# Sparse attention: exponents moved away from the second counts, scores in one run, blocks by query halves, flag reported without a drain

### What does this kernel compute?

```python
scores = jnp.einsum('bhnd,bhmd->bhnm', q, k) / jnp.sqrt(jnp.float32(hd))
topk_vals = jax.lax.top_k(scores, k_value)[0]          # k_value = N // 2 = 512
threshold = topk_vals[..., -1:]
scores = jnp.where(scores < threshold, jnp.float32(-1000000000.0), scores)
attn = jax.nn.softmax(scores, axis=-1)
out = jnp.einsum('bhnm,bhmd->bhnd', attn, v)
```

### What was edited?

In ScalarE's program no exponent stands beside the second counts: exponents 0 to 7 stand beside the first counts, 8 to 15 beside the third, and the product of a group is copied out in the next iteration, behind its second `second`. TensorE makes scores 2 to 7 in one run, and only then goes on with the blocks from the fourth. The 16 blocks are ordered by halves of the queries (eight key tiles for queries 0 to 511, then eight for the rest), each with its own product. The ring `PR` has eight buffers where it had four. VectorE increments `exact` by a semaphore instruction in place of a drain that increments it.

```diff
--- before.py
+++ after.py
@@ -633,7 +633,7 @@
         aug_parts = sb("aug_parts", [P, HD], BF16)
         augT = [sb(f"augT{i}", [P, HD], BF16) for i in range(3)]
         identb = sb("identb", [P, P], BF16)
-        PRING = 4
+        PRING = 8
         PR = [sb(f"PR{i}", [P, HALF]) for i in range(PRING)]
         oT = two(sb, "oT", [P, HALF])
 
@@ -675,7 +675,6 @@
         LOADS = 8
         AUGS = 4
         BLK = NB * T
-        PAIRS = T
         CNT = 3 * T
         UNROLL = 30
         FIRST = 6
@@ -752,7 +751,7 @@
                     load_a(k + 2, par)
                 if do_c:
                     if steady or k - 3 >= 0:
-                        sp.wait_ge(pv_done, PAIRS * (k - 2))
+                        sp.wait_ge(pv_done, BLK * (k - 2))
                     load_d(k - 1, 1 - par)
                     sp.wait_ge(augT_done, k)
                     rows = qb2[1 - par][ROWS:ROWS + PARTS, :].rearrange("i (t q r) -> i t q r", q=GH, r=HD)
@@ -965,33 +964,33 @@
                 def exponent(j):
                     act.wait_ge(d_done, BLK * g + j + 1)
                     if steady or k > 2 or j >= PRING:
-                        act.wait_ge(pv_done, PAIRS * g + (j - PRING) // 2 + 1)
+                        act.wait_ge(pv_done, BLK * g + j - PRING + 1)
                     nc.scalar.activation(PR[j % PRING][:, :], ps_d[j % DB][:, :], ACT.Exp,
                                          scale=SCALE).then_inc(exp_done, 1)
 
                 def copy_product():
-                    act.wait_ge(pv_done, PAIRS * (g + 1))
-                    if steady or k >= 4:
-                        act.wait_ge(at_stored[par], turn(k, par, -4, 16 * NB) + 16 * NB)
-                    nc.scalar.copy(oT[par][:, :], ps_m[:, :]).then_inc(copied, 1)
+
+                    act.wait_ge(pv_done, BLK * g)
+                    if steady or k >= 5:
+                        act.wait_ge(at_stored[old], turn(k, par, -5, 16 * NB) + 16 * NB)
+                    nc.scalar.copy(oT[old][:, :], ps_m[:, :]).then_inc(copied, 1)
+
 
                 for t in range(T):
                     if do_b:
                         second(t)
-                    if do_d and t >= 4:
-                        exponent(t - 4)
+                    if do_e and t == 1:
+                        copy_product()
                 for t in range(T):
                     if do_a:
                         first(t)
-                    if do_d and t >= 1 and t < 7:
-                        exponent(t + 3)
+                    if do_d:
+                        exponent(t)
                 for t in range(T):
                     if do_b:
                         third(t)
-                    if do_d and t < 6:
-                        exponent(t + 10)
-                    if do_d and t == 6:
-                        copy_product()
+                    if do_d:
+                        exponent(T + t)
 
             run(act, iteration)
 
@@ -1178,7 +1177,7 @@
                                         search(False)
                             dve.drain()
                         dve.drain()
-                    dve.drain().then_inc(exact, 1)
+                    dve.sem_inc(exact, 1)
                 if do_a:
                     for t in range(2, 6):
                         evacuate(t)
@@ -1238,12 +1237,12 @@
 
                 def distance(j):
 
-                    t, nh = j // NB, j % NB
+                    t, nh = j % T, j // T
                     s = slice(nh * HALF, (nh + 1) * HALF)
                     if j == 0:
                         pe.wait_ge(d_loaded[par], turn(k, par, -2, 16 * (LOADS + 1)) + 16 * (LOADS + 1))
                         pe.wait_ge(rows_loaded[par], turn(k, par, -2, 16 * AUGS) + 16 * AUGS)
-                    if j < NB:
+                    if t == 0:
                         pe.wait_ge(m_ready, T * g + T // NB * (nh + 1))
                     if j >= DB:
                         pe.wait_ge(exp_done, BLK * g + j - DB + 1)
@@ -1259,15 +1258,14 @@
                                                 start=False, stop=(i == T // NB - 1))
                     last.then_inc(d_done, 1)
 
-                def products(t):
-
-                    pe.wait_ge(exp_done, BLK * g + NB * (t + 1))
-                    if t == 0 and (steady or k > 2):
+                def product(j):
+
+                    t, nh = j % T, j // T
+                    pe.wait_ge(exp_done, BLK * g + j + 1)
+                    if j == 0 and (steady or k > 2):
                         pe.wait_ge(copied, g)
-                    for h in range(NB):
-                        last = nc.tensor.matmul(ps_m[h * COLS:(h + 1) * COLS, :], v_in[par][:, t, :],
-                                                PR[(NB * t + h) % PRING][:, :], start=(t == 0), stop=(t == T - 1))
-                    last.then_inc(pv_done, 1)
+                    nc.tensor.matmul(ps_m[nh * COLS:(nh + 1) * COLS, :], v_in[par][:, t, :], PR[j % PRING][:, :],
+                                     start=(t == 0), stop=(t == T - 1)).then_inc(pv_done, 1)
 
                 if do_a:
                     scores(0)
@@ -1275,15 +1273,14 @@
                 if do_d:
                     for j in range(DB):
                         distance(j)
-
-                for j in range(DB, BLK + DB):
-                    if do_a and j - DB < T - 2:
-                        scores(2 + j - DB)
-                    if do_d:
+                if do_a:
+                    for t in range(2, T):
+                        scores(t)
+                if do_d:
+                    for j in range(DB, BLK + DB):
                         if j < BLK:
                             distance(j)
-                        if j >= DB + 1 and (j - DB) % NB == 1:
-                            products((j - DB) // NB)
+                        product(j - DB)
 
             run(pe, iteration)
 
```

### What did one profiled run look like?

One profiled execution on the slowest core, in us unless ns is written; L12 is line 12 of the kernel. 1 busy time (PEld: TensorE's weight loads), 2 busy tenths in 40 slices (PEclk: granted clock), 3 DMA queues, 4 the chain that ended last, 5 costly groups with the idle time before them and its releaser, 6 DMA issues. The chain is left out here.

```text
span 6446.0 us, 105175 instructions
## 1 busy us (share of the span) xinstructions
PE 4869.0 (76%) x24652; PEld 2261.9 (35%) x24652; DVE 4913.0 (76%) x8051; ACT 5027.7 (78%) x8882; POOL 3435.0 (53%) x6900
## 2 busy tenths in 40 slices
PE   7876676777777777777777777677777777767888
PEld 4443222333332332323333333233333333325665
DVE  6674877888887888878888888788788788755665
ACT  3434988999998998989999999899999899852333
POOL 2222655666665655656666666566666566542221
PEclk9888888988888888888888889888888898878899
DMA  4342111111111111111111111111111111113332
GB/s 147 141 164 97 49 42 46 48 49 50 51 50 41 49 51 41 50 43 49 50 49 51 50 48 48 47 48 48 48 51 50 42 51 50 41 38 110 113 115 76
DMA packets 398148, 400.03 MB, mean 62 GB/s; under 512 B 206320, under 2 KB 273904, under 8 KB 397296
## 3 DMA queue, kind: packets, MB, share of 16 engines
q1 hardware_dynamic: 397296, 391.50, 19.4%
HBM read 288.36 MB, written 102.24 MB: 61 GB/s over the span
## 5 line engine op out<-in xcount | busy, mean ns | idle before, releaser
L946 ACT ACTIVATE sign_out<-Z,tneg 128x1024 bf16<-128x1024 f32 x3072 | 3510.0, 1144 | 189.4 <-DVE Z L1117 163.5
L1117 DVE TENSOR_SCALAR_CACHE_REDUCE Z<-ps_s,shift_in 128x1024 f32<-128x1024 f32 x1024 | 1299.4, 1280 | 602.7 <-PE ps_s L1235 559.5
L806 POOL TENSOR_SCALAR Y<-Z,y_scale,y_bias 128x1024 f32<-128x1024 f32 x1024 | 1398.7, 1373 | 221.7 <-issue 180.1
L969 ACT ACTIVATE PR<-ps_d 128x512 f32<-128x512 f32 x2048 | 1211.7, 592 | 357.5 <-PE ps_m L1268 202.3
L1252 PE MATMUL ps_d<-qa,ka 128*128 128x512 bf16 x2048 | 873.5, 427 | 759.3 <-DVE M L1107 624.1
L1268 PE MATMUL ps_m<-PR,v_in 128*64 128x512 f32 x4096 | 1160.7, 646 | 347.5 <-ACT PR L969 347.5
L1128 DVE MAX8 cand<-Y 128x8 f32<-128x1024 f32 x1024 | 1234.5, 1215 | 0.0
L1233 PE MATMUL ps_s<-ka,qa 128*128 128x512 bf16 x2048 | 885.3, 432 | 204.8 <-DVE Z L1117 158.6
L1123 DVE TENSOR_SCALAR Y<-Y 128x1024 int32<-128x1024 int32 x1024 | 776.6, 758 | 191.1 <-POOL Y L806 191.1
L1257 PEld LDWEIGHTS ps_d<-identb,M 128*128 128x128 bf16 x8192 | 705.3, 107 | 599.8 <-issue 203.7
L1257 PE MATMUL ps_d<-identb,M 128*128 128x128 bf16 x8192 | 881.5, 236 | 0.0
(11 more groups left out here) (173 smaller groups left out, 5377.3 us busy)
## 6 DMA issues: line engine op xcount, KB each, us to landing
qa<-q_parts SPq DMA_DIRECT2D x512, 128.0 KB
ka<-k_parts SPq DMA_DIRECT2D x256, 128.0 KB
ka<-k_parts SPq DMA_DIRECT2D x512, 64.0 KB
qb<-q_parts SPq DMA_DIRECT2D x256, 128.0 KB
kb<-k_parts SPq DMA_DIRECT2D x512, 64.0 KB
q_parts<-p_qp SPq DMA_DIRECT2D x16, 1536.0 KB, 5.2
k_parts<-p_kp SPq DMA_DIRECT2D x16, 1536.0 KB, 5.2
att<-oT SPq DMA_DIRECT2D x256, 66.0 KB
```

The lines of the kernel that those rows point to most:

```text
L806: nc.gpsimd.tensor_scalar(Y[t % YRING][:, :], zo[:, t, :], y_scale[:, t:t + 1], y_bias[:, t:t + 1], ALU.mult, ALU.add).then_inc(y_ready, 1)
L946: nc.scalar.activation(sign_out[t % 2][:, :], source[:, t, :], ACT.Sign, bias=at[:, t:t + 1], scale=BELOW, accum_out=acc[r][:, t:t + 1]).t ...
L969: nc.scalar.activation(PR[j % PRING][:, :], ps_d[j % DB][:, :], ACT.Exp, scale=SCALE).then_inc(exp_done, 1)
L1117: nc.vector.tensor_scalar(zn[:, t, :], ps_s[t % 2][:, :], shift_in[old][:, t:t + 1], None, ALU.add, ALU.max, accum_out=top[:, t:t + 1]).th ...
```

### How fast was the old version?

| what | value |
|---|---|
| median of 3 runs | 6445.7 us (6444.77 to 6451.87) |
| profiled execution | 6447.76 us |
| its span | 6446.0 us |
| granted TensorE clock, mean | 0.874 |
| ScalarE busy | 5027.7 us (78%) |
| VectorE busy | 4913.0 us (76%) |
| TensorE busy, matmuls | 4869.0 us (76%) |
| GpSimd busy | 3435.0 us (53%) |
| ScalarE Sign, L946, 3072 of them | 3510.0 us, mean 1144 ns |
| ScalarE Exp, L969, 2048 of them | 1211.7 us, mean 592 ns |
| GpSimd distances, L806, 1024 of them | 1398.7 us, mean 1373 ns |

### What happened to the run time?

New time over old: 1.0075, so slower.

The kernel with the change takes 6495.36 us (median of 4 runs, 6489.61 to 6502.35), the kernel before beside it 6448.78 us. The ratio is 1.0075, with a 95% interval of 1.0063 to 1.0088: slower by three quarters of a per cent.

The account below looks back on a forecast made before the run. The GpSimd loop from VectorE's flag to the threshold was to become the bound of the attention groups. Gains of 0.7 + 0.25 = 0.95 us a group, times 128 about 122 us, gave 6325 us, range 6180 to 6430.

Parts of the forecast that it names:

- the GpSimd loop from the flag to the threshold: Attention groups: VectorE's flag, GpSimd's `below` and distances, ranking, threshold; claimed to stay and become the bound, shortened only 0.1 to 0.4 us.
- nearly always busy: GpSimd in an attention group, from `below` at 2998.73 to the last distances' end at 3022.29; claimed to have little idle time.
- eight buffers take the products off the path: TensorE in the attention groups: eight PR buffers, with the new order, remove most of ScalarE's 2.4 us a group waiting for TensorE.
- The term of 0.7 us a group: GpSimd's wait for ScalarE's last third count, where the loops meet; claimed to go entirely as ScalarE no longer ends last.
- The drain: VectorE's report of the flag: leaving out the drain gains 0.1 to 0.4 us a group; loads and branch set the report.
- earlier evacuations do not help: VectorE's evacuations in the attention groups: ending earlier does not shorten the GpSimd loop, as GpSimd was not waiting for them.
- The way to slower: Attention groups: TensorE starts distances late, ScalarE's third counts end about 0.5 us later, 64 us in all, 6510 us; slower 0.10.

### Why was the prediction wrong?

The prediction was 6325 us, faster by about 2%; the change is slower by 0.75%.

The main cause of the measured outcome is the order of the blocks by query halves. Before, the products of a key tile with the two halves of the queries ran at the same time on TensorE (four matmuls in 1.08 us); now each product runs alone (two matmuls in 1.07 us), 7.45 us more TensorE time a group. The last products of a group push the first scores of the next back, to 3.08 us after the previous group's threshold from 1.48 us ahead of it. VectorE's second evacuation waits for these scores, and the loads of the flag stand behind it. So VectorE's report of the flag, for which GpSimd waits before its distances, came 0.45 us later (10.40 against 9.95 us after that threshold), and GpSimd's chain behind it took 28.8 us in either kernel. With the order by pairs of halves alone put back the kernel took 6435.76 us, 0.9969 of the kernel before. With the flag's loads alone moved in front of the evacuations, and TensorE busy for 5515.2 us as against 5527.9 us, it took 6459.49 us, 1.0008. So by these two runs most of the cost of the halves goes over the flag.

Point by point:

- Which loop bounds: the prediction said that the GpSimd loop from the flag to the threshold stays and takes over as the bound. That held: from report to threshold it was 28.84 us before and 28.76 us after, while the waits of ScalarE's exponents for TensorE fell from 121.3 to 52.1 us in 2000 us. GpSimd was less full there than "nearly always busy": 19.67 us of the 23.56 us from `below` to the end of the last distances.
- The step that failed first: that eight buffers take the products off the path. It took a product's price as it was and never asked what a product costs without its partner; what it costs is 7.45 us more a group (2114.7 against 1160.7 us of TensorE in all), and that made the report 0.45 us later, where the prediction had it 0.1 to 0.4 us earlier. The row to look at was that of four matmuls in 1.08 us with a mean of 646 ns each: four times 646 is 2.58 us, so they overlap two by two. TensorE's lateness was looked for only in ScalarE's exponents, not in the scores, the first thing that TensorE does for the next group and that VectorE's queue waits for.
- The term of 0.7 us a group, GpSimd's wait for the last count, was also mis-sized. The flag is reduced only behind four mask tiles, so most of that wait was slack. The reduction's own wait for GpSimd, 2000 to 4000 us, in the kernel before and then with pairs put back:

```profile
DVE bad_col L1016 <- POOLq L819: 20.4, 50, 1.3
```

```profile
DVE bad_col L1015 <- POOLq L818: 10.5, 51, 0.9
```

  That is 0.4 us a group before, and 0.2 us with pairs, where ScalarE's third counts ended 1.3 us earlier (37.72 against 39.02 us after the previous group's threshold). So 0.2 us was to be had, and the fifth mask tile (it follows the flag) did start 0.18 us earlier (3.83 against 4.01 us). The report came only 0.04 us earlier: the scores are later even then (they start at 1.12 us against -1.48 us), and the loads, which before began 0.04 us behind the start of the sixth mask tile, now began 0.18 us behind it. Here the expected gain went. 0.10 us a group was left, some 13 us in all; the medians give 0.3% (0.2 to 0.4).
- The drain: the prediction gave 0.1 to 0.4 us, and said that the loads and the branch set the report. The reason was right. The size was at or below the low end: 0.07 us from branch to report between the two kernels, 0.10 us with the drain put back, and no difference in time (1.0072 against 1.0075).
- That earlier evacuations do not help was right: the eighth ended 20.55 us after the threshold, 23.69 us before, and VectorE spent it waiting for distances (626.7 us against 191.1 us).
- The way to slower was named wrongly: it had TensorE start its distances late and ScalarE end its third counts 0.5 us later for it. TensorE was late, with its scores, but the third counts ended 0.44 us earlier than before (38.58 against 39.02 us).

What stays open: which of the other parts of the change brings the 0.3% that is left with pairs was not separated. Nor was a report tried whose branch also stands in front of the evacuations. With pairs and the loads in front of the evacuations (6441.84 us, 0.9984 of the kernel before) the report came no earlier than with pairs alone (9.97 against 9.91 us after the threshold), so no run shows what an earlier report would be worth there.

### What carries over to other kernels?

Before an order of matmuls is changed, see whether neighbours overlap (count times mean, against the busy time of the group: 2.3 times it where these products ran in pairs, 1.2 times where they ran alone): two half-wide products that stand side by side cost one, and apart they cost two. A full engine hurts first where another engine's in-order queue waits for it, and that may be a wait for something else than the work made slower; follow what stands behind each wait in that queue. An engine's measured wait is worth only what is not slack behind it: look for the next thing that would hold the same work.

### What did the runs show of the hardware?

- The report of a flag is dear on VectorE's queue: four register loads and the sum take 2.04 us up to the branch, and from the branch to GpSimd's first work it is 3.20 us before and 3.13 us after the change, with a drain of 96 ns in it or without. The Trainium skill, "Runtime: NRT & Kernel Launch", Instruction fetch mechanics, says that a taken branch whose target lies outside the fetched window must wait for a fetch by DMA. The traces fit it: in each of the 120 groups in which the flag was not set, an 8 KB packet of the instruction queue starts 0.5 to 2.0 us after the branch (median 1.01 us before the change, 1.02 us after, and the packet takes 0.43 to 0.44 us), where only 18% of stretches of that length, taken at random, hold one. No run shows what the step costs without the fetch.
- TensorE's matmuls slowed down behind a stretch with much idle time in the kernel after (timeline):

```profile
3017.48 0.38 PE L1234 MATMUL ps_s<-kb,qb 128*128 128x512 bf16 x1
3020.24 0.39 PE L1232 MATMUL ps_s<-ka,qa 128*128 128x512 bf16 x1 [2.38 <-DVE Z L1116]
...
3023.14 0.61 PE L1232 MATMUL ps_s<-ka,qa 128*128 128x512 bf16 x1 [1.70 <-DVE Z L1116]
3023.54 0.63 PE L1234 MATMUL ps_s<-kb,qb 128*128 128x512 bf16 x1
```

  The first matmul behind the gap of 2.38 us still took 0.39 us; behind the second gap, of 1.70 us, they took 0.61 to 0.63 us. The granted clock was 1.00 from 3017 to 3020 us, where TensorE was busy for 0.86 of 3.00 us, and 0.50, the lower of its two levels (1.2 GHz), from 3023 to 3027 us. TensorE then worked without a gap, and from 3030 us on the clock was 1.00 again. The fuller TensorE idled less and had the higher mean granted clock over the span: 0.949 after, 0.874 before, 0.903 with pairs put back.
